# A routed feed-forward kernel: register reads moved ahead, rank loads cut by tile, the last loads and stores on two queues, and no fillers before the diagonal products

**Profile.** The page is one execution under the profiler, slowest core; times in us unless marked ns, Lnnn a source line. Parts: engine busy times, 40 slices in busy tenths (PEclk is TensorE's granted clock), DMA queues, the critical chain, the costliest instruction groups (busy, mean ns, idle before and its releaser), DMA issues.

```text
span 204.4 us, 4225 instructions
## 1 busy us (share of the span) xinstructions
PE 190.3 (93%) x1077; PEld 162.0 (79%) x1077; DVE 142.8 (70%) x442; ACT 84.6 (41%) x224; POOL 91.5 (45%) x103
## 2 busy tenths in 40 slices
PE   7889999999968989999999999999999999978990
PEld 5458777788946879999999999989999999956670
DVE  0699999989686598888865765785555555559165
ACT  2275665514005366666633344334334433345000
POOL 0243234000057757777667777773333344426000
PEclk9999999999999999999999999999999999999579
DMA  6990124667314899999523343443332222298264
GB/s 206 369 358 2 55 89 135 141 141 146 71 42 140 249 322 299 288 273 292 208 84 124 127 152 128 133 142 122 109 105 100 80 77 73 69 377 248 82 200 162
DMA packets 21448, 33.32 MB, mean 163 GB/s; under 512 B 3280, under 2 KB 16472, under 8 KB 21339
## 3 DMA queue, kind: packets, MB, share of 16 engines
q1 hardware_dynamic: 17347, 23.73, 37.8%
q0 software_dynamic: 3792, 8.40, 12.9%
q10 hardware_dynamic: 288, 0.93, 1.4%
HBM read 20.72 MB, written 8.26 MB: 142 GB/s over the span
## 4 chain that ended last, share of the span: by engine, by line
PE 71%; DVE 10%; DMA 8%; SPq 4%; issue 4%; ACT 1%; POOL 1%; DVEq 0%; POOLq 0%
PE bank L1189 19%; PE bank L1210 17%; PE bank L1064 7%; PE bank L1174 4%; PE bank L1199 4%; PE bank L1088 3%; PE bank L1181 3%; DMA blocks<-xr 3%; DMA spare<-results 3%; SPq L320 3%; PE bank L1309 2%; PE bank L1137 2%; PE bank L1053 2%; DVE stats L579 2%; PE bank L1028 2%
## 5 line engine op out<-in xcount | busy, mean ns | idle before, releaser
L389 POOL DMA_INDIRECT results<-spare,goal_i x47 | 48.3, 1028 | 40.2 <-DVE spare L845 34.4
L1210 PE MATMUL bank<-arena,spare 88*128 x188 | 48.3, 380 | 0.0
L382 POOL DMA_INDIRECT blocks<-rows,fetch_i x32 | 32.4, 1011 | 33.1 <-DVE fetch_i L766 23.6
L1189 PE MATMUL bank<-split,xg_hi 128*128 x188 | 45.5, 324 | 1.4 <-issue 0.7
L1189 PEld LDWEIGHTS bank<-split,xg_hi 128*128 128x128 f32 x188 | 32.8, 188 | 2.1 <-issue 2.1
L1210 PEld LDWEIGHTS bank<-arena,spare 88*128 88x128 f32 x188 | 31.9, 189 | 2.7
L533 ACT ACTIVATE spare<-bank 128x176 f32<-128x176 f32 x47 | 14.9, 317 | 37.3 <-PE bank L1189 36.6
L1189 PE MATMUL bank<-split,xg_lo 128*128 x94 | 30.3, 322 | 0.0
L836 DVE TENSOR_TENSOR spare<-bank,spare 128x176 f32<-128x176 f32 x47 | 16.0, 341 | 20.4 <-ACT spare L533 19.6
L528 ACT CAST xg_hi<-bank 128x256 fp32r<-128x256 f32 x47 | 17.5, 373 | 27.5 <-PE bank L1174 26.9
L845 DVE COPY spare<-bank 128x256 f32<-128x256 f32 x47 | 19.8, 422 | 10.4 <-PE bank L1210 10.3
(11 more groups left out here) (172 smaller groups left out, 263.6 us busy)
## 6 DMA issues: line engine op xcount, KB each, us to landing
xg<-blocks SPq DMA_DIRECT2D x46, 128.0 KB
spare<-w_in SPq DMA_DIRECT2D x16, 352.0 KB, 4.8
arena<-w_in SPq DMA_DIRECT2D x1, 2816.0 KB
split<-results SPq DMA_DIRECT2D x2, 1024.0 KB, 7.1
spare<-wpack SPq DMA_DIRECT2D x3, 385.0 KB, 7.6
blocks<-xr SPq DMA_DIRECT2D x4, 256.0 KB, 6.5
rows<-blocks SPq DMA_DIRECT2D x4, 256.0 KB, 2.3
spare<-results SPq DMA_DIRECT2D x1, 1024.0 KB, 5.9
```

The source lines that it names most:

```text
L382: pool.indirect_dma_start(out=blocks[:, t % BRING, :], out_offset=None, in_=rows[:, :], in_offset=bass.IndirectOffsetOnAxis(ap=fetch_i[:, ...
L389: pool.indirect_dma_start(out=results[:, :], out_offset=bass.IndirectOffsetOnAxis(ap=goal_i[:, j:j + 1], axis=0), in_=result[:, slot, :], ...
L1189: ins = pe.matmul(dst, a[:, par, half, :], split[:, bass.ds(e, 1), w, cols].rearrange("p a n -> p (a n)"), start=False, stop=half == KD - ...
L1210: ins = pe.matmul(dst, e_ht[:, par, half, :], w2[:, bass.ds(e, 1), half, :].rearrange("p a n -> p (a n)"), start=half == 0, stop=half == 1)
```

**Starting point.**

| what | value |
|---|---|
| device time, median of 3 | 205.53 us (205.13 to 206.87) |
| profiled execution, its own time | 206.64 us |
| span of the profile | 204.4 us |
| TensorE matmul busy | 190.3 us (93%) |
| VectorE busy | 142.8 us (70%) |
| ScalarE busy | 84.6 us (41%) |
| GpSimd busy | 91.5 us (45%) |
| granted TensorE clock, mean | 0.982 |
| chain that ended last | PE 71%, DVE 10%, DMA 8%, SPq 4%, issue 4% |

**Task.**

```python
x = x + xattn(layernorm(x), ctx)      # 4 x 256 tokens of 256, context of 128
x = x + ffn(layernorm(x))

def ffn(x):                           # 1024 tokens, D = 256, INTER = 176
    scores = softmax(x @ gate_w.T)    # 16 experts
    weights, indices = top_k(scores, 4)
    y = sum over the four experts e of a token:
        weight * ((silu(x @ w1[e].T + b1[e]) * (x @ w3[e].T + b3[e])) @ w2[e].T + b2[e])
    z = shared expert, the same form with 352 inner units
    return y + z
```

**Change tried.** On SyncE's queue the index of a block is read before the wait for its gather, the twelve counts are read at tiles 28, 31 and 34, each early rank is loaded by eight transfers and not one, and the last rank's loads and the stores are shared with ScalarE's queue. TensorE reads the expert's number two tiles ahead, and the ten fillers ahead of the diagonal products are gone. The turned weights are handed to ScalarE by halves, one tile of rank 1 is added inside the last tile, the table of Silu is asked for right after `copy_goal`, and in the head some operations change places.

```diff
+READ_DUE = (28, 31, 34)
 # sync: load_tile
+                home = sp.value_load(plan[0:1, 1, j:j + 1], min_val=0, max_val=BRING - 1)
                 if j < BLOCKS:
                     sp.wait_ge(gathered[j % GATHERS], 16 * (j // GATHERS + 1))
-                home = sp.value_load(plan[0:1, 1, j:j + 1], min_val=0, max_val=BRING - 1)
...
+            def read_due(r):
+                if r == 0:
+                    sp.wait_ge(due_ready, 1)
+                counts[r] = [sp.value_load(due[0:1, n, r:r + 1], min_val=16, max_val=16 * (TILES // RING + 1))
+                             for n in range(RING)]
...
+                if j in READ_DUE:
+                    read_due(READ_DUE.index(j))
...
-            sp.wait_ge(due_ready, 1)
-            counts = [[sp.value_load(due[0:1, n, r:r + 1], min_val=16, max_val=16 * (TILES // RING + 1)) for n in range(RING)]
-                      for r in range(EARLY_RANKS)]
             for r in range(EARLY_RANKS):
                 for n in range(RING):
                     sp.wait_ge(scattered[n], counts[r][n])
-                sp.dma_start(picked[r], by_rank[r]).then_inc(early_in[r], 16)
+                for t in range(TT):
+                    sp.dma_start(picked[r][:, t], by_rank[r][:, t]).then_inc(early_in[r], 16)
...
-            for t in range(TT):
+            for t in range(0, TT, 2):
                 sp.dma_start(picked_last[:, t], results[...]).then_inc(picked_in[t], 16)
-            for t in range(TT):
+            for t in range(0, TT, 2):
                 sp.wait_ge(y_done, t + 1)
                 sp.dma_start(out[t * P:(t + 1) * P, :], x1[:, t, :]).then_inc(stored, 16)
 # scalar
             copy_goal()
+            act.activation(primer[:], minus_half[:], ACT.Silu)
...
-            act.wait_ge(dense_done, 1)
             for n in range(2):
+                act.wait_ge(dense_done, n + 1)
                 act.copy(dense_t[:, n * HALF:(n + 1) * HALF], bank[0:E, n, :]).then_inc(dense_copied, 1)
+            # the same waits as on sync, then tiles 1, 3, 5, 7 of the last rank's loads and of the stores
 # vector: the first half of steps_of now runs before fetch_table, the second (values_of) behind it;
 # first_moments(2) now stands behind row_max(0) and first_norm(0)
+                if j == TILES - 1:
+                    add_rank(1, range(1))
...
-            add_rank(1, range(TT))
+            add_rank(1, range(1, TT))
 # tensor: keys(1) now stands ahead of energies(0), energies(1) ahead of queries(1)
-                e = owner[j] = expert(j)
+                e = owner[j]
...
+                if j + 2 < TILES:
+                    owner[j + 2] = expert(j + 2)
...
             for t in range(TT):
                 ins = pe.transpose(bank[0:E, t // 4, t % 4 * P:(t % 4 + 1) * P], lg_exp[:, t, :], ident)
-            ins.then_inc(dense_done, 1)
+                if t % 4 == 3:
+                    ins.then_inc(dense_done, 1)
...
-            for n in range(FILL):
-                pe.matmul(bank[:, 6, 0:2 * P], sums[:, 1, :], cb[:, BEFORE:GRID].bitcast(BF16), start=True, stop=True)
-            pe.wait_ge(early_in[2], 16)
+            pe.wait_ge(early_in[2], 16 * TT)
```

More of the change, by code:

```diff
@@ L53 @@
 ABOVE = 2 * TT * TOPK * P
-EARLY_RANKS, COUNTED, FILL = TOPK - 1, 22, 10
+EARLY_RANKS, COUNTED = TOPK - 1, 22
+READ_DUE = (28, 31, 34)
 WARM = 17
@@ L307, in _ @@
                 load_tile(n, n)
+            counts = {}
+            def read_due(r):
[3 more added lines that the diff above has]
+                             for n in range(RING)]
             def tile(j, slot, par):
@@ L562, in _ @@
             each_tile(tile)
-            act.wait_ge(dense_done, 1)
             for n in range(2):
+                act.wait_ge(dense_done, n + 1)
                 act.copy(dense_t[:, n * HALF:(n + 1) * HALF], bank[0:E, n, :]).then_inc(dense_copied, 1)
+            for n in range(RING):
+                act.wait_ge(scattered[n], turn_of(TILES - 1 - (TILES - 1 - n) % RING))
+            act.wait_ge(t_down, TILES)
+            for t in range(1, TT, 2):
+                act.dma_start(picked_last[:, t], results[(t * TOPK + TOPK - 1) * P:(t + 1) * TOPK * P, :]).then_inc(picked_in[t], 16)
+            for t in range(1, TT, 2):
+                act.wait_ge(y_done, t + 1)
+                act.dma_start(out[t * P:(t + 1) * P, :], x1[:, t, :]).then_inc(stored, 16)
         @block.vector
@@ L790, in steps_of, with values_of @@
                 link(dve.reduce_sum(of_step[:], by_step[:], AX.X))
+            def values_of():
+                number = cb[:, ROW:ROW + 1]
                 link(dve.tensor_scalar(values[:, 2:3], number, of_step[:, 2:3], float(BLOCKS - 1), ALU.subtract, ALU.min))
@@ L872, in tile @@
                     add_rank(0, range(TT)[3 * (j - TILES + 3):3 * (j - TILES + 4)])
+                if j == TILES - 1:
+                    add_rank(1, range(1))
             def add_rank(r, tiles):
                 dve.wait_ge(weight_ready, 1)
-                dve.wait_ge(early_in[r], 16)
+                dve.wait_ge(early_in[r], 16 * TT)
                 if r > 0:
@@ L907, in _ @@
             first_moments(1)
-            first_moments(2)
             row_max(0)
             first_norm(0)
+            first_moments(2)
             dve.wait_ge(warmed, 1)
@@ L963, in _ @@
             steps()
+            steps_of()
             fetch_table()
-            steps_of()
+            values_of()
             owners()
@@ L1228, in _ @@
             queries(0)
+            keys(1)
             energies(0)
+            energies(1)
             queries(1)
-            energies(1)
-            keys(1)
             pe.wait_ge(cb_in, 16)
@@ L1286, in _ @@
             pe.wait_ge(spread_set, 1)
+            for j in range(2):
+                owner[j] = expert(j)
             turn_x(0, 0, 0)
```

**Predicted.** TensorE is busy in nearly every stage, so time is gained where it, or the end behind it, waits. The terms 0.8 + 1.5 + 0.8 + 2.0 = 5.1, taken as 4.9, gave 200.6 us, range 198.8 to 203.2.

**After the run.** Run time went down by 2.7%.

The changed kernel took 201.13 us (median of 4 runs, 199.77 to 202.32), the one before 206.20 us in the same comparison (4 runs, 205.13 to 208.78). The ratio is 0.9734, with a 95% interval from 0.9677 to 0.9791: faster by 2.1 to 3.2%. The profiled execution took 202.32 us with a span of 200.1 us, against 206.64 us and 204.4 us, so the two traces have 4.3 us between them. Of the four runs of the changed kernel this is the slowest and the one with the lowest mean clock (0.977; the run of 199.77 us had 0.988).

What follows compares the result with a forecast made beforehand.

Steps and rivals of the forecast that it cites:

- The entry: Head, the queue copying the second tile's rows: reading its index before the gather has landed saves 0.8 us.
- The reordered moments: Head: operations that change places move nothing, since VectorE has the same work to do.
- The late load of rank 0: End of the tiles: counts read at tiles 28 to 34 start the load some 5 us sooner, ending VectorE's wait: -1.5 us.
- The last scatter: End: waited for 5.2 us against a median of 3.7, beside rank 2's load; with that load ahead, -0.8 us.
- The fillers: End: without ten fillers and with weights handed by halves, the products' first pair precedes the last rank's landing: -2.0 us.
- The slower end that was named: End: rank 2's eight issues take 3.65 us, last part lands near 193.5, products end at 200.3: 206.8 us.

**Why the prediction was right.**

**What made the kernel faster.** Three parts of the change, at three places, each on the path that sets the end: the entry to the tiles (SyncE's queue reads a block's index before it waits for the gather, half of the step table is made before the search is done, TensorE reads the expert's number two tiles ahead), the twelve counts read during the tiles and not ahead of rank 0's load, and the ten fillers gone. With these three alone put into the kernel before, it took 201.24 us, a ratio of 0.9779 (0.9694 to 0.9864), where the whole change measured 0.9734 (0.9677 to 0.9791). Between the two traces the gains are 1.15 us at the entry to the tiles, 1.53 us at the last tiles and 2.06 us ahead of the diagonal products; half a microsecond came back behind them.

**The time.** 200.6 us was predicted, 4.9 us less than 205.53, in a range of 198.8 to 203.2; measured were 201.13 us, 5.07 below the 206.20 of its own comparison and 4.40 below 205.53. The sum had four terms, and one of them named a place that was not on the path.

**The entry: 0.8 us predicted, 1.15 measured.** The prediction said that reading the block's index ahead of the gather's landing takes 0.8 us out of the chain. With that move alone the steady run of tiles began 0.84 us sooner, so the mechanism and the size were right. The split of the step table and the early reading of the expert's number were given no time; with all three, the way from the search to the tiles was 1.11 us shorter. The 0.3 us more may be theirs, but two traces with the same entry differ by as much (32.23 and 32.49 us for that way). The reordered moments were said to move nothing, and the search ended at 56.28 against 56.21. The Silu table's load, which the sum left out, moved into idle time: ScalarE loads it at 59.01 in the changed kernel and at 62.46 before, between the copy of the first tile and the shared expert's last Silu.

```profile
59.01 1.28 ACT L534 ACT_TABLE_LOAD   x1
```

The page "ScalarE: Activation LUTs" of the Trainium skill, section "What ACT_TABLE_LOAD costs", gives about 1283 ns for such a load; this row agrees. The way from the search to the tiles was as long in the kernel of three parts, without that move (31.01 us), as in the changed one (31.08), so hiding the load brought nothing that these traces show.

**The late load of rank 0: 1.5 us predicted, 1.53 measured.** The prediction said that twelve register reads hold up a megabyte that VectorE then waits 1.60 us for, and with it the last tiles. They ran from 168.7 to 175.8 us. With only the reads moved, the load was issued at 170.44, as soon as the queue had its last block out, and not at 175.97; the wait was gone and the stretch from the down product of tile 44 to the second biases fell from 6.32 to 5.00 us. The sum gave the reads no price in their new place. In that trace the first four stood ahead of the copies of the blocks and held up the tiles by 0.8 us; in the changed kernel they did not.

**The last scatter: 0.8 us predicted, and this step was wrong.** The prediction held that rank 2's load beside it made the last scatter take 5.2 us and that its earlier landing would count. In the changed kernel it was waited for until 2.8 us after its start, but with only the fillers put back, and the same loads in the same order, until 4.7 us (184.81 to 189.51). So the order of the loads does not explain the 2.8 us. Nor was it on the path: in the changed kernel VectorE waited 3.91 us for the products and not for the last rank. The earlier scatter did not even bring the last rank sooner: that rank's first load went out at 187.65 and landed 3.6 us later, at 191.3, where in the kernel of three parts it went out at 189.05 and landed 2.0 us later, at 191.1. Only there, with the products earliest, did VectorE wait for the last rank, 0.52 us. In that kernel the scatter's last packet ended at 187.77 and the queue was held until 189.05, with the DMA engines idle (DMA share 0.00):

```profile
188.00:190.00 2.00, 2.00 (x7) 1.49 (x6) 0.16 (x1) 0.00 (x0) 0.00 (x0) 0.68 0.00 0
```

The page "DMA: Bandwidth & Descriptors" of the Trainium skill, section "Anatomy of one DMA — SWDGE (gpsimd) path", says that the fixed cost is mostly completion, the wait until the last byte is confirmed, longest for writes to HBM. An idle DMA stretch with the waiter still held fits that.

What made it 2.8 us once and 4.6 to 5.2 us in the seven other traces is not shown by an experiment, but the traces have a lead. In all seven a 16 KB packet of the queue that the profile calls "instruction" took about 1 us there, and the scatter's last three packets went at its end. With the fillers put back, from 187.2 to 188.3 us (queue, packets, MB, share of the 16 engines' time):

```profile
q8 instruction: 1, 0.02, 5.2%
...
q0 software_dynamic: 3, 0.00, 0.3%
```

In the changed kernel that packet ran from 188.75, and the scatter's packets had ended at 187.05, where with the fillers put back they ended at 188.24. That is 1.2 us of the 1.9 between the two kernels; the rest is open.

**The fillers: 2.0 us predicted, 2.06 measured in their stretch, about 1.5 at the end.** That ten fillers at half clock delayed the products was right: without them alone these started at 191.94 and not at 193.96; put back into the changed kernel, they moved from 189.16 to 190.87. The prediction let the gain count in full because VectorE's additions take nearly as long as products at 1.2 GHz. They take less, 0.73 us a pair against 0.79 for a product: the pairs were held up once more, 0.56 us, and the last additions came only 1.35 us sooner (199.97 against 201.32). Counted from the second biases it is 1.58 us, and 1.51 with the fillers put back into the changed kernel. In the changed kernel the stretch from the first use of the last rank to the last additions is 0.36 us longer than before for the same reason. The time alone, with only the fillers gone, was 205.40 us, ratio 0.9948 (0.9892 to 1.0003).

**The slower end that was named** did not come. Rank 2's eight loads were to land near 193.5 and hold the products up; they went out from 180.86 and the last landed at 187.4, before the products at 189.16.

That the sum lay so near is in part luck. The traces lie 4.3 us apart where the terms add up to 5.1: 0.35 more at the entry, the 0.8 of the scatter not there, and 0.5 given back behind the products. The medians, 5.07 us apart, are of four runs each, which spread over 3.65 us for the kernel before and 2.55 for the changed one.

**What to carry to other kernels.**

Register reads in a queue are work on the path when the queue has a transfer to send behind them: read an index while the queue still waits for the data, and counts while the queue has nothing else to do. Twelve such reads took 7 us; four of them among the copies of a full queue held up the tiles by 0.8 us in one trace. Cut two traces at the same instructions and compare the stretches; starts in absolute times mix an early shift with a late one, and a gain at the entry can be lost at the end (0.84 us sooner into the tiles, and no time that could be told from before). Fillers for the clock are to be measured with and without: here they took 2.3 us at half clock and brought back about a third of it.

**What had not been expected of the hardware.**

The clock at the end fell in all but one of the profiled executions, and not at one place of the program. Before, it was at 1.00 up to 190 us and at 0.52 from 190 to 192; in the changed kernel it was at 0.84 from 186 to 188; with the index alone read first, the second biases began 0.87 us sooner and were caught by the fall (5.26 us for 4.53). In the trace with the counts read early it never fell while TensorE worked: second biases, fillers and products took 3.69, 1.26 and 3.62 us, where the trace before shows 4.53, 2.31 and 5.08. The window just ahead was as thinly busy in both:

```profile
186.00:188.00 2.00, 1.25 (x11) 0.86 (x9) 2.00 (x7) 1.05 (x2) 1.70 (x2) 1.00 0.92 314
```

That is the trace with the counts read early; before, TensorE was busy for 1.24 of these 2 us. Further back the two differ: from 182 to 184, where rank 0's late load kept TensorE waiting before, it was busy for 0.56 us, and for all of 2.00 with the counts read early. That gap alone does not settle it, as the kernel of three parts has none either (1.83 us) and its clock fell, at 188 to 190. The clock also fell at the other end of the tiles, in four of the eight traces, among them the one with the counts read early: 0.52, 0.50 and 0.50 in the three windows from 56 to 62 us, where the trace before has 1.00, and its tiles began 0.8 us later. So the same end costs up to 3 us more or less by where the fall comes, which is as much as any one part of this change brought; it is probably why the runs of one kernel differ by 2 us and more (the changed kernel's fastest run had the highest mean clock, its slowest the lowest), and why the parts had to be read from stretches of the traces. What decides the fall was not tried.
